# A ninth table held on chip for three blocks, five tiles' rows fetched by SyncE, and a reordered start

## What was changed

A ninth table (feature 20) is loaded and split during block 0 and looked up on chip in blocks 2, 4 and 6; elsewhere it is gathered as before. SyncE fetches feature 9 row by row for five tiles (640 rows) instead of feature 21 for three, with byte offsets that ScalarE has multiplied out, in batches of 48 or 64 rows per tile, ahead of the spreading of the next block's numbers. GpSimd's gathers become 277. The six extra loads of the row numbers go: VectorE casts from the copy that GpSimd uses. ScalarE makes a first small copy before the numbers arrive and takes each table's high part before the numbers' copy. The gathered features are grouped by neighbours, the dense one in the fourth group. Some buffers are shared (the second hidden layer lies in the dot products' scratch), with added waits, and fills are moved in the first and last block.

```diff
+    NINTH, NINTH_BLOCKS = 20, [2, 4, 6]
+    ONEHOT = [f for group in LOOKUPS for f in group] + [NINTH]
+    GROUPS = [[12, 13, 14, 15], [17, 18, 19, 20], [21, 22, 23, 24], [25, NF], [0, 3, 6, 9], [4]]
     GATHERED = [f for group in GROUPS for f in group if f != NF]
     SLOTS = GATHERED + [NF]
-    ROW_BATCH = 16
-    BY_ROW, BY_ROW_BLOCKS = 21, [3, 5, 7]
+    ROW_BATCH, ROW_BYTES = 16, 4 * D
+    BY_ROW, BY_ROW_TILES = 9, [(2, 0), (3, 0), (4, 1), (5, 1), (7, 0)]
+    BATCHES = [3, 3, 4] * 4 + [0, 0]
...
+    def filled_of(g, s):
+        return [f for f in GROUPS[g] if not (f == NINTH and s in NINTH_BLOCKS)]
+
     def gathers_of(s, t, part):
-        return [f for g in PARTS[part] for f in GROUPS[g] if f != NF and not by_row(s, t, f)]
+        return [f for g in PARTS[part] for f in filled_of(g, s) if f != NF and not by_row(s, t, f)]
...
+        def spreads_until(s):
+            return sum(1 + first_tile(u % RING) for u in range(1, s + 1))
...
-            for at, tiles in ID_RUNS:
-                sp.dma_start(ids_raw[:, at, :], ids_v[:, tiles, :]).then_inc(ids_loaded, 16)
...
+            def spread_ids(u, half):
+
+                sp.wait_ge(onehot_built, hot(u - 1, HALF) if half == 0 else hot(u, 0))
+                row = ids_dram[u * NI + half * HALF:u * NI + (half + 1) * HALF + half, :]
+                if first_tile(u % RING) == 0:
+                    sp.dma_start(ids_half_of(half), bass.AP(row.tensor, row.offset, [[0, RP], [SB, HALF + half], [1, SB]])).then_inc(ids_spread[half], 16)
+                else:
+                    for t in range(2):
+                        sp.dma_start(ids_half_of(half)[:, :, (1 - t) * P:(2 - t) * P],
+                                     bass.AP(row.tensor, row.offset + t * P, [[0, RP], [SB, HALF + half], [1, P]])).then_inc(ids_spread[half], 16)
...
+            sp.wait_ge(lo_ready, ROWS_PLACES + 1)
+            load_table(NO)
+            spread_ids(1, 1)
...
+            def load_rows(batch):
+
+                n, c = batch // (P // ROW_BATCH), batch % (P // ROW_BATCH) * ROW_BATCH
+                s, t = BY_ROW_TILES[n]
                 if n >= 2:
-                    wait_drained(sp, BY_ROW_BLOCKS[n - 2], ROWT[1][ROW_GROUP])
-                k = s * NT + NO
-                place = 1 if first_tile(s % RING) == 0 else 0
-                for c in range(quarter * P // 4, (quarter + 1) * P // 4, ROW_BATCH):
-                    _, numbers = nc.values_load_multi_w_load_instructions(
-                        row_ids[k:k + 1, place, c:c + ROW_BATCH], engines=[mybir.EngineType.SP],
-                        min_val=0, max_val=tables[BY_ROW].shape[0] - 1, skip_runtime_bounds_check_because="row numbers lie within their table")
-                    for j, number in enumerate(numbers):
-                        sp.dma_start(rows_by_row[c + j:c + j + 1, n % 2, :],
-                                     tables[BY_ROW][bass.ds(number, 1), :]).then_inc(rows_by_row_loaded[n % 2], 16)
-
+                    before, at = BY_ROW_TILES[n - 2]
+                    wait_drained(sp, before, ROWT[at][ROW_GROUP])
+                k = s * NI + NT
+                _, places = nc.values_load_multi_w_load_instructions(
+                    row_ids[k:k + 1, t, c:c + ROW_BATCH], engines=[mybir.EngineType.SP],
+                    min_val=0, max_val=(tables[BY_ROW].shape[0] - 1) * ROW_BYTES,
+                    skip_runtime_bounds_check_because="row numbers lie within their table")
+                for j, place in enumerate(places):
+                    sp.dma_start(rows_by_row[c + j:c + j + 1, n % 2, :].bitcast(u8),
+                                 by_row_bytes[bass.ds(place, ROW_BYTES)].unsqueeze(0)).then_inc(rows_by_row_loaded[n % 2], 16)
...
+                    for batch in itertools.islice(batches, BATCHES[2 * (s - 1) + t]):
+                        load_rows(batch)
...
             def gram_beside_lookups(s, phase, t):
-                parts = [(k, n) for k in range(t * NO // 2, (t + 1) * NO // 2) for n in range(4)]
+                parts = [(k, n) for k in range(t * HALF, HALF if t == 0 else hots_of(s + 1)) for n in range(4)]
+                share = -(-len(parts) // GP)
                 gram(s, phase, t, (0,))
                 for g in range(1, GP):
                     gram(s, phase, t, (g,))
-                    for k, n in parts[2 * (g - 1):2 * g if g < GP - 1 else len(parts)]:
+                    for k, n in parts[share * (g - 1):share * g if g < GP - 1 else len(parts)]:
...
+                    rows_fill(s, 1, 3)
+                    z_fill(s, 0)
                     next_layer1(s - 1)
                     wait_drained(pe, s, ROWT[1][DENSE_GROUP])
                     tile_dense(phase, 1)
-                    z_fill(s, 0)
-                    rows_fill(s, 1, 3)
...
-            for g in range(len(GROUPS)):
+            for g in range(3):
                 rows_fill(0, 0, g)
             lookup(0, NL - 1)
+            for g in range(3, len(GROUPS)):
+                rows_fill(0, 0, g)
...
+            copy(first_copy[:, :], minus_row[:, :])
...
+                high_table(k)
                 if k in AT:
                     drain_ids(0, AT.index(k))
-                act.wait_ge(table_loaded[k], 32)
-                copy(table_hi[:, k], table_raw[k]).then_inc(hi_ready, 1)
+                if k == 1:
+                    act.activation(row_ids[:, :, :], idsp.rearrange("k (t c) -> k t c", t=2), ACT.Copy,
+                                   scale=float(ROW_BYTES)).then_inc(row_ids_ready, 1)
...
+                if not mlp:
+                    split(NO)
...
+            dve.wait_ge(gather_ids_loaded, 16)
+            for k, f in enumerate(ONEHOT + [BY_ROW]):
+                last = dve.tensor_copy(ids_half[:, :, k::NI], gather_ids[:, :, f].rearrange("p (s t) -> p t s", t=2))
```

More of the change, by code:

```diff
@@ L19 @@
 from contextlib import ExitStack
+import itertools
 def dlrm_tower(nc, dense, ids, tables, w1, b1, w2, b2, w3, out):
     fp32, f32r = mybir.dt.float32, mybir.dt.float32r
-    fp16, i32 = mybir.dt.float16, mybir.dt.int32
+    fp16, i32, u8 = mybir.dt.float16, mybir.dt.int32, mybir.dt.uint8
     ALU = mybir.AluOpType
@@ L50, in dlrm_tower @@
     LOOKUPS = [[5, 16], [1, 2], [7, 8], [10, 11]]
-    ONEHOT = [f for group in LOOKUPS for f in group]
-    GROUPS = [[0, 3, 6, 9], [12, 13, 14, 15], [20, 22, 24, NF], [17, 18, 19], [21, 23, 25], [4]]
+    NINTH, NINTH_BLOCKS = 20, [2, 4, 6]
+    ONEHOT = [f for group in LOOKUPS for f in group] + [NINTH]
+    GROUPS = [[12, 13, 14, 15], [17, 18, 19, 20], [21, 22, 23, 24], [25, NF], [0, 3, 6, 9], [4]]
     GATHERED = [f for group in GROUPS for f in group if f != NF]
     SLOTS = GATHERED + [NF]
-    ROW_BATCH = 16
-    BY_ROW, BY_ROW_BLOCKS = 21, [3, 5, 7]
+    ROW_BATCH, ROW_BYTES = 16, 4 * D
+    BY_ROW, BY_ROW_TILES = 9, [(2, 0), (3, 0), (4, 1), (5, 1), (7, 0)]
+    BATCHES = [3, 3, 4] * 4 + [0, 0]
     def by_row(s, t, f):
-        return f == BY_ROW and t == 1 and s in BY_ROW_BLOCKS
+        return f == BY_ROW and (s, t) in BY_ROW_TILES
     DENSE_GROUP = [NF in group for group in GROUPS].index(True)
@@ L73, in dlrm_tower @@
     DENSE_SLOT = SLOTS.index(NF)
-    NG, NO = len(GATHERED), len(ONEHOT)
-    NT = NO + 1
+    NG, NT = len(GATHERED), len(ONEHOT)
+    NO, NI = NT - 1, NT + 1
     ROWS = tables[ONEHOT[0]].shape[0]
@@ L81, in dlrm_tower, with hots_of, hot, groups_of @@
     NL = len(LOOKUPS)
-    AT = [sum(len(x) for x in LOOKUPS[:g]) for g in range(NL)]
+    LOOKUPS = LOOKUPS + [[NINTH]]
+    AT = [sum(len(x) for x in LOOKUPS[:g]) for g in range(NL + 1)]
     HOTS = 2
     HALF = NO // 2
+    def hots_of(s):
+        return NO + (s in NINTH_BLOCKS)
+    def hot(s, k):
+        return sum(hots_of(u) for u in range(s)) + k
+    def groups_of(s):
+        return NL + (s in NINTH_BLOCKS)
+    def pair(s, g):
+        return sum(groups_of(u) for u in range(s)) + g
     assert AT[NL // 2] == HALF
@@ L114, in dlrm_tower @@
     assert QG * 4 * GC <= 512
-    assert sorted(ONEHOT + SLOTS) == list(range(F)) and all(tables[f].shape[0] == ROWS for f in ONEHOT)
+    assert sorted(ONEHOT[:NO] + SLOTS) == list(range(F)) and all(tables[f].shape[0] == ROWS for f in ONEHOT)
     ROWT = [[("rows", t, g) for g in range(len(GROUPS))] for t in range(2)]
@@ L178, in dlrm_tower @@
                         place(gram_sb[:, :, :, :].rearrange("p a f q -> p (a f q)"), 0)])
-        assert len(table_raw) == NO and DENSE_SLOT * D >= ROWS_PLACES * CH * D
+        table_raw.append(table_raw[ROWS_PLACES])
+        assert len(table_raw) == NT and DENSE_SLOT * D >= ROWS_PLACES * CH * D
         w1z_hi = sb("w1z_hi", [ZK, ZC, N1], f32r)
@@ L206, in dlrm_tower @@
         last_zp = [gramp[1][0:ZK, 0:P], gramp[0][0:ZK, 0:P], gramp[1][0:ZK, P:2 * P]]
-        ids_loaded = sem("ids_loaded")
         gather_ids_loaded = sem("gather_ids_loaded")
-        table_loaded = [sem(f"table_loaded{k}") for k in range(NO)]
+        table_loaded = [sem(f"table_loaded{k}") for k in range(NT)]
```

(117 more changed lines are left out.)

71 lines of the change are left out of this document (32 added, 39 removed).

## The computation

```python
e = jnp.stack([tbl_0[ids[:, 0]], tbl_1[ids[:, 1]], ..., tbl_25[ids[:, 25]]], axis=1)
combined = jnp.concatenate([e, r_dense_x[:, None, :]], axis=1)        # (2048, 27, 128)
interact = jnp.einsum('bfd,bgd->bfg', combined, combined)
z = interact[:, _TRIU_I, _TRIU_J]                                     # 351 pairs
h = jnp.concatenate([z, r_dense_x], axis=1)                           # 479 = 351 + 128
h = jnp.maximum(h @ W_top1 + b_top1, 0.0)                             # (479, 512)
h = jnp.maximum(h @ W_top2 + b_top2, 0.0)                             # (512, 256)
y = h @ W_top3                                                        # (256, 1)
```

## The kernel as it stood

| | before |
|---|---|
| median of 3 runs | 396.22 us (396.10 to 396.88) |
| profiled execution | 396.85 us, span 395.1 us |
| TensorE matmul busy | 361.6 us (92%), 2910 matmuls, granted clock 1.0 |
| GpSimd busy | 281.6 us (71%), 285 gathers |
| ScalarE, VectorE busy | 247.1 us (63%), 208.8 us (53%) |
| DMA moved | 30.45 MB, mean 77 GB/s |
| SyncE's waits for VectorE's one-hots | 72.7 us |
| SyncE's wait for ScalarE's copies | 16.9 us |

### Its profile

One profiled execution on the slowest core, in us unless ns is written; L12 is line 12 of the kernel. 1 busy time (PEld: TensorE's weight loads), 2 busy tenths in 40 slices (PEclk: granted clock), 3 DMA queues, 4 the chain that ended last, 5 costly groups with the idle time before them and its releaser, 6 DMA issues. The chain is left out here.

```text
span 395.1 us, 9211 instructions
## 1 busy us (share of the span) xinstructions
PE 361.6 (92%) x2910; PEld 345.1 (87%) x2910; DVE 208.8 (53%) x791; ACT 247.1 (63%) x712; POOL 281.6 (71%) x292
## 2 busy tenths in 40 slices
PE   0788798999999999979999999989999999989887
PEld 0667798989998999979998999979999999979785
DVE  5896766444565447453474447463564447540344
ACT  2564666755766576656768467556767557667552
POOL 5877777777777777777777777777777777777400
PEclk9999999999999999999999999999999999999999
DMA  6985522212222221322222221312323222111100
GB/s 158 248 216 146 152 79 56 81 57 72 70 61 78 61 81 49 87 56 62 80 60 79 63 81 53 85 54 62 80 59 79 59 58 60 49 54 56 40 2 1
DMA packets 19849, 30.45 MB, mean 77 GB/s; under 512 B 8612, under 2 KB 12012, under 8 KB 19801
## 3 DMA queue, kind: packets, MB, share of 16 engines
q0 software_dynamic: 9120, 18.70, 17.9%
q1 hardware_dynamic: 10681, 11.17, 10.5%
HBM read 29.80 MB, written 0.05 MB: 76 GB/s over the span
## 5 line engine op out<-in xcount | busy, mean ns | idle before, releaser
L395 POOL DMA_INDIRECT rows<-in_tbl,gather_ids x285 | 280.8, 985 | 89.2 <-issue 86.6
L703 ACT ACTIVATE gram_sb<-gramp 27x104 f32<-27x104 f32 x488 | 121.6, 249 | 72.1 <-PE gramp L501 67.0
L879 DVE TENSOR_SCALAR onehot<-ids_all 125x256 fp32r<-125x256 f16 x512 | 128.0, 311 | 61.0 <-PE lookp L445 57.7
L501 PE MATMUL gramp<-features 128*123 128x104 f32 x992 | 122.7, 269 | 2.5 <-ACT features L703 2.3
L501 PEld LDWEIGHTS gramp<-features 128*123 128x123 f32 x992 | 116.3, 187 | 4.4 <-issue 4.2
L445 PE MATMUL lookp<-onehot,table_hi 125*128 125x256 f32 x512 | 79.3, 297 | 6.1 <-DVE onehot L879 6.0
L445 PE MATMUL lookp<-onehot,table_lo 125*128 125x256 f32 x512 | 75.7, 291 | 0.0
L445 PEld LDWEIGHTS lookp<-onehot,table_hi 125*128 125x128 f32 x512 | 66.8, 193 | 8.4 <-DVE onehot L879 8.4
L445 PEld LDWEIGHTS lookp<-onehot,table_lo 125*128 125x128 f32 x512 | 66.2, 193 | 0.0
L703 ACT ACTIVATE features<-fillp 128x512 f32<-128x512 f32 (+1 forms) x64 | 48.7, 761 | 2.9 <-PE fillp L472 2.1
L890 DVE STREAM_TRANSPOSE gram_sb<-gram_sb 128x832 f32<-128x832 f32 (+2 forms) x18 | 17.1, 948 | 48.5 <-issue 44.6
(11 more groups left out here) (81 smaller groups left out, 234.6 us busy)
## 6 DMA issues: line engine op xcount, KB each, us to landing
rows_by_row<-in_tbl SPq DMA_DIRECT2D x384, 0.5 KB
rows<-in_tbl,gather_ids POOLq DMA_INDIRECT x285, 2.5
ids_all<-ids_dram SPq DMA_DIRECT2D x14, 250.0 KB
features<-in_tbl SPq DMA_DIRECT2D x4, 448.0 KB
rows<-in_r_dense_x SPq DMA_DIRECT2D x16, 64.0 KB
rows<-in_tbl SPq DMA_DIRECT2D x2, 448.0 KB
w_sb<-in_W_top SPq DMA_DIRECT2D x1, 512.0 KB
scratch<-in_tbl SPq DMA_DIRECT2D x1, 448.0 KB
```

The lines of the kernel that those rows point to most:

```text
L395: pool.indirect_dma_start(rows[:, t, SLOTS.index(f), :], None, tables[f], bass.IndirectOffsetOnAxis(ap=gather_ids[:, s * 2 + t, f:f + 1], ...
L501: last = pe.matmul(bank[0:GW, q * 4 * GC:(q + 1) * 4 * GC], quad.rearrange("d j f -> d (j f)")[:, 0:GW], quad[:, :, 0:GC], start=True, sto ...
L703: return act.activation(o, i, ACT.Copy)
L879: last = dve.tensor_scalar(onehot[:, k % HOTS, c, :], ids_all[0:RP, g, j, :], float(c), None, ALU.is_equal)
```

## Measured

The edit hardly moved the run time (+0.45%).

The changed kernel is slower: 398.17 us median (397.24 to 399.76) against 396.10 us (395.90 to 396.88) in seven executions each. The ratio is 1.0045, with a 95% interval of 1.0030 to 1.0061. The forecast was 392.4 us. The profiled execution took 398.81 us, with a span of 397.0 us.

The account below looks back on a forecast made before the run. GpSimd's gathers were taken as the limit, TensorE's own work a few microseconds below. 396.2 - 6.9 (row waits) - 2.5 (start) + 5.1 (lookups) = 391.9, raised to 392.4 us for ScalarE waits; range 388.5 to 396.4 us.

Parts of the forecast that it names:

- The start was counted as 2.5 us: Before the first lookup: earlier cast of the numbers and ScalarE's 1.28 us table load moved save up to 2.8, taken as 2.5.
- the relief was counted as 6.9 us: Eight gathers fewer take 10.3 us off GpSimd's issue; only TensorE's 6.9 us of waits for gathered rows can come back.
- the lookups were counted as 5.1 us: TensorE's stream: three more lookups at 1.92 us are 5.8 us; with six transposes gone, 5.1 us is added.
- the 0.5 us that the forecast had set aside: Some row waits turn into waits for ScalarE's copies, so the sum of 391.9 us was raised to 392.4 us.
- Two engines are close to the limit at once.: GpSimd issues 285 gathers, one every 1.29 us, without real wait; TensorE's own work is next, a few microseconds below.
- The removed gathers of block 2 should keep this from being eaten by the gathers.: With the later groups of a tile, fewer block 2 gathers keep the start's 2.5 us from being lost to gathers.
- The rival, SyncE.: SyncE's 256 more rows at 0.46 us, 118 us against 90 us waited, come late: about 401 us; held unlikely, slower overall 0.15.

Follow-up runs that it names:

- the kernel with both: Changed kernel with the weights' 28 loads ahead of SyncE's wait and 48 idle TensorE transposes at the start: 398.95 us, ratio 1.0054 to the kernel before.

## Afterwards

### Why the prediction was wrong

**The main cause.** The changed kernel is slower because the ninth table's lookups cost TensorE more than the relief of GpSimd gave back, while the earlier start brought nothing. A lookup in the ninth table is 16 more matmuls in TensorE's stream. A stretch from the second tile's dot products of one block to the first tile's of the next takes 25.94 us where it holds a ninth lookup and 23.90 us where it does not: 2.04 us for each lookup, 6.1 us for three. Before the change the seven stretches of that kind took 24.20 to 25.23 us, 171.9 us in all, because TensorE stood in some of them for gathered rows; seven at 23.90 us would be 167.3 us. So the relief of GpSimd was worth 4.6 us and its price was 6.1 us. The net loss of 1.5 us, with small changes elsewhere, is the 1.7 us by which the traces drift apart between tile 1 and tile 15.

With whole kernels, the lookups show their price only once the start is mended too. With the first layer's weights loaded earlier, the kernel took 399.13 us with the three lookups and 394.86 us without them, 0.6% faster than the kernel before the change (ratio 0.9937, 0.9911 to 0.9963). With the weights loaded late, the kernel without the lookups still took 397.55 us (ratio 1.0025, 1.0001 to 1.0050). In the same way, the earlier loads are worth 2.7 us without the lookups and nothing with them (a ratio of 1.0046 to the kernel before, against 1.0045 with the late loads). Why neither change alone helps the median stays open.

**The sum.** The forecast of 392.4 us was 5.8 us too low. The start was counted as 2.5 us gained and lost 0.3 us by tile 1, a miss of 2.8 us; the relief was counted as 6.9 us and was 4.6 us, 2.3 us; the lookups were counted as 5.1 us and cost 6.1 us, 1.0 us. Less the 0.5 us that the forecast had set aside, these make 5.6 us. The start is the largest of the three.

**"Two engines are close to the limit at once."** Right, and this is why the change was so sensitive. With 277 gathers TensorE is the limit: from tile 1 to tile 15 the changed kernel takes 316.7 us. Without the ninth lookups (283 gathers, weights late) it takes 311.9 us, 3.1 us less than the old kernel's 315.0 us: with two gathers fewer than the old kernel and a tile 1 that starts 1.5 us later, it waits only 1.1 us for rows behind tile 1. With the weights early as well, tile 1 starts 3.0 us earlier, the waits for rows rise again to 7.0 us, and the trace starts tile 15 no earlier (375.33 us against 375.23 us).

**The 6.9 us of waits for rows were counted as a gain of 6.9 us.** This term failed by 2.3 us. They went (1.6 us are left, at the start), but from 110 to 372 us TensorE now waits 3.0 us for VectorE's low part of the dot products against 0.8 us before, 0.8 us for its packing and 1.2 us for nothing the profile names. The prediction allowed 0.5 us for such waits and looked for them in ScalarE's copies. The chain of drain, turn, pack, transpose and split lay hidden under the waits for rows: without the ninth lookups, TensorE waits 3.1 us for the low part where it waits little for rows, and 1.2 us where the 7.0 us of waits for rows are back.

**The three lookups were counted as 5.1 us.** They cost 6.1 us. The 0.96 us for eight matmuls was right (5.8 us for three lookups, less 0.7 us for transposes). Behind each ninth lookup stands a wait of about 0.3 us, three in all, for the dot products that VectorE packs after one more one-hot set.

**The start was counted as 2.5 us,** because the numbers are cast from an earlier copy and ScalarE's table load is out of the way. The mechanism was right and larger: the first lookup came 4.4 us earlier, the dot products of tile 0 3.4 us earlier. But nothing of it reached tile 1 (+0.3 us). In the trace, 1.6 us went in a wait for the last gathered row of tile 0, the clock fell to 1.2 GHz at 37 us, and TensorE waited 2.6 us behind the first layer's weights, whose loads had slid behind 13.7 us in which SyncE waited, first for VectorE's one-hots and in the last 3.6 us for the stored row numbers. The prediction counted what the tables and numbers gain by their new places and said nothing of the weights. With the weights early and 48 idle transposes in the gaps, the clock stayed at 1.0 from 28 us up to tile 1. The page "TensorE: Matmul & The Clock Gate" of the Trainium skill, section "What's actually happening", says that throttled is the default and activity lifts it; the trace agrees in that the added activity kept the clock up.

**"The removed gathers of block 2 should keep this from being eaten by the gathers."** This step, that the gain of the start would not be lost to waits for rows, failed by itself. With the weights early and the gaps filled, tile 1 started at 58.96 us, 2.95 us before the old kernel, and then TensorE stood 2.7 us for the rows of tile 2, which no removed gather helps, and the clock fell there (0.66 from 80 to 84 us). Tile 2 started at 86.26 us, as in the old kernel (86.25 us), and the whole took 398.95 us. The first gathers that the change removes are those of tile 4.

**The rival, SyncE.** That SyncE, with 256 more rows to issue one by one, would come late did not come true. In the changed kernel 48 rows by single DMAs took 18.63 us, 0.39 us a row against 0.46 us before, and TensorE never waited for them.

**What stays open.** The changed kernel and those derived from it scatter by 2 to 4 us, the old one by 1 us beside it and by up to 2.7 us later. The kernel with the weights first has four executions of ten at 397.0 to 397.6 us and six at 399.1 to 399.8 us, with no execution of the second kind traced. The mean granted clock sorts them in part. With the weights first, three executions at 0.987 took 399.8 us in the mean, six at 0.991 took 398.3 us and one at 0.996 took 397.0 us; with idle transposes in TensorE's gaps as well, four at 0.991 took 399.9 us and eight at 0.995 to 1.0 took 398.3 us. The kernel before shows it too: beside these runs nine executions at 0.996 took 397.4 us and thirty at 0.999 or 1.0 took 396.4 us. So a slow execution is mostly one in which the clock was low for longer. Whether the low clock costs the time or a stop that comes ahead of it is not shown. A stop at tile 2 as in the trace of the kernel with both would fit, but was only seen there.

### What to carry to other kernels

When two engines take turns as the limit, the gain of relieving one is bounded by what the other needs without any wait at all, so take the longest stretch without waits as its pace, and not the busy time plus the waits that go. Work moved from the relieved engine to the other must cost less than that difference: here 6.1 us were paid for 4.6 us. An earlier start is worth only what the other engine's line lets through: in one trace here the waits for gathered rows took back all of 3.0 us. And when an issue order is changed, look at everything that now stands behind a wait, not only at what the change meant to move; two losses can also hide each other, so that each must be removed before the other shows in the time.

### What the runs showed of the hardware

- A 40 KB store issued by SyncE behind 4 MB of table loads landed 13.7 us after its issue (13.7 to 15.2 us in the seven traces with this order of tables and store).
- TensorE's granted clock fell to its lower level in a stretch where the engine had never stood for more than 1.6 us at once (2.47 of 4 us busy from 32 to 36 us). With idle transposes in the gaps ahead and the weights early it did not fall, although one wait there was 2.57 us long, and fell behind a later wait, of 2.05 us, at tile 2. The kernel before was busy for only 2.31 of the 4 us from 40 to 44 us and its clock stayed at 1.00. In these rows neither the length of one wait nor the busy time of one such stretch tells when the clock falls.
- A single-row DMA whose place is read from a register took SyncE 0.46 us with a row number (32 in 14.69 us) and 0.39 us with a byte offset (48 in 18.63 us).
